# Running the expert only on the chosen patches: rows in patch order copied in DRAM, 128 slots gathered and scattered by indirect DMA, program unrolled

### Which function is being tuned?

```python
v = _gn(x)                                     # group norm, 32 groups of 4 channels
pooled = v.reshape(b, c, gh, p, gw, p).mean(axis=(3, 5))
r1 = silu(bn(conv2d(pooled, rw1), rg1, rb1))   # 128 -> 32
scores = sigmoid(conv2d(r1, rw2) + rbias2).reshape(b, 576)
top_vals, top_idx = top_k(scores, 144)
sel = patches[top_idx]                         # (b*144, 128, 4, 4)
y = pixel_unshuffle(sel, 2)                    # 512 channels, 2 x 2
y = silu(bn(conv2d(y, ew1), eg1, eb1))         # 512 -> 64
y = silu(bn(conv2d(y, dww, groups=64, pad=1), dwg, dwb))   # 3 x 3, depthwise
y = bn(conv2d(y, ew2), eg2, eb2)               # 64 -> 512
refined = pixel_shuffle(y, 2) * top_vals
delta = zeros.at[top_idx].set(refined)         # back to the image's layout
out = x + delta
```

### What was edited?

The input is passed twice, once as before and once with one row of 2048 values (8 KB) per patch, and the output has that second layout as well; the turning is outside the kernel. Every image is still loaded for the patch sums (now all on VectorE) and the squares, but the output comes from a copy of the patch rows from DRAM to DRAM, on the queue of the loads. From the ranks the kernel makes one-hot rows, and matmuls against the patch numbers and scores give the list of chosen rows. 8 x 144 = 1152 chosen patches fill 9 tiles of 128 slots. For each tile GpSimd gathers 128 rows by an indirect DMA; TensorE transposes them, ScalarE normalises them out of PSUM, the expert runs on 256 columns, and conv2 gives its result with slots on partitions. VectorE multiplies by the coefficient and adds it to the gathered rows, and GpSimd scatters these over the copied ones. The loops are unrolled, and the extra matmuls on ones are gone. Tile n-1 is worked on while image n is ranked. Cut to its core:

```diff
-        def _(sp):                      # loads, stores of the added-to chunks
+            def copy_chunk(n, q):
+                r = slice(n * NP + q * CH_ROWS, n * NP + (q + 1) * CH_ROWS)
+                sp.dma_start(out[r, :], patches[r, :]).then_inc(copied[n][q], 16)
...
+            for n in range(B):
+                if n + 3 == SLOTS - 1:
+                    sp.wait_ge(weights_ready, 1)
+                if SLOTS <= n + 3 < B:
+                    sp.wait_ge(square_done, (n + 4 - SLOTS) * PIECES)
+                    sp.wait_ge(piece_pooled, (n + 4 - SLOTS) * PIECES)
                 for q in range(CHUNKS):
+                    if n + 3 < B:
+                        load_chunk(n + 3, q)
+                    copy_chunk(n, q)
...
+            def gather(m):
+                pool.wait_ge(index_ready, m + 1)
+                if m >= SELS:
+                    pool.wait_ge(scattered[m - SELS], 16)
+                nc.gpsimd.indirect_dma_start(out=sel[m % SELS][:, :], out_offset=None, in_=patches,
+                                             in_offset=IndirectOffsetOnAxis(ap=index[:, m:m + 1], axis=0)).then_inc(gathered[m], 16)
+
+            def scatter(m):
+                pool.wait_ge(refined, 2 * m + 2)
+                for n in (m - 1, m):
+                    if 0 <= n < B:
+                        for q in range(CHUNKS):
+                            pool.wait_ge(copied[n][q], 16)
+                nc.gpsimd.indirect_dma_start(out=out, out_offset=IndirectOffsetOnAxis(ap=index[:, m:m + 1], axis=0),
+                                             in_=sel[m % SELS][:, :], in_offset=None).then_inc(scattered[m], 16)
...
+            for n in range(B):
+                rstd_of(n)
+                gather(n)
+                if n:
+                    scatter(n - 1)
+            gather(B)
+            scatter(B - 1)
+            scatter(B)
...
+            def normalise_turned(m, j):             # ScalarE
+                act.wait_ge(turned_ps, 2 * m + j + 1)
+                cut = min(TILE, (TOPK * m) % TILE if m < B else TILE)
+                for n, part in ((m - 1, slice(0, cut)), (m, slice(cut, TILE))):
+                    if part.start < part.stop:
+                        done = nc.scalar.activation(
+                            sel_t[:, :, :, j, part].rearrange("c r i s -> c i r s"),
+                            pairs[:, j, :, :].rearrange("c i (r s) -> c i r s", r=4)[:, :, :, part],
+                            ACT.Identity, scale=rstd[:, n:n + 1], bias=shift[:, n:n + 1])
+                done.then_inc(turned_read, 1)
...
+            for n in range(B + 1):                  # ScalarE
+                if n < B:
+                    if n + 1 < B:
+                        square(n + 1, 0)
+                    router(n)
+                    if n + 1 < B:
+                        square(n + 1, 1)
+                    scores(n)
+                if n:
+                    normalise_turned(n - 1, 0)
+                    normalise_turned(n - 1, 1)
+                if n + 1 < B:
+                    square(n + 1, 2)
+                if n:
+                    hidden1(n - 1)
+                if n + 1 < B:
+                    square(n + 1, 3)
+                if n:
+                    hidden2(n - 1)
+                if n + 1 < B:
+                    square(n + 1, 4)
+                    square(n + 1, 5)
+                    channel_sums(n + 1)
...
+            for n in range(B):                      # VectorE
+                mean(n)
+                if n + 1 < B:
+                    pool_piece(n + 1, 0)
+                variance(n)
+                if n + 1 < B:
+                    first_mean(n + 1)
+                router_weights(n)
...
+                if n + 1 < B:
+                    pool_piece(n + 1, 1)
+                router_bias(n)
+                if n + 1 < B:
+                    pool_piece(n + 1, 2)
+                own_scores(n)
+                compare(n, range(0, NRB))
+                places(n)
+                if n + 1 < B:
+                    pool_piece(n + 1, 3)
+                indices(n)
+                if n:
+                    refine(n - 1, 0)
+                    refine(n - 1, 1)
+                if n + 1 < B:
+                    pool_piece(n + 1, 4)
+                    pool_piece(n + 1, 5)
+            for m in (B - 1, B):
+                refine(m, 0)
+                refine(m, 1)
...
+            def turn(m, j):                         # TensorE
+                if j == 0:
+                    pe.wait_ge(gathered[m], 16)
+                if m:
+                    pe.wait_ge(refined, 2 * m - 1 + j)
+                v = sel[m % SELS][:, :].rearrange("s (i j r c) -> s i j r c", i=2, j=2, r=4)
+                for i in range(2):
+                    for r in range(4):
+                        done = nc.tensor.transpose(pairs[:, j, i, TILE * r:TILE * r + TILE], v[:, i, j, r, :], s_at("ident"))
+                done.then_inc(turned_ps, 1)
...
+            def conv2(m, j):
+                pe.wait_ge(h2_ready, m + 1)
+                pe.wait_ge(turned_read, 2 * m + j + 1)
+                for i in range(2):
+                    half = slice(HID * i, HID * i + HID)
+                    nc.tensor.matmul(pairs[:, j, i, :], ones[half, :], b2[half, :], start=True, stop=False)
+                for i in range(2):
+                    half = slice(HID * i, HID * i + HID)
+                    done = nc.tensor.matmul(pairs[:, j, i, :], h2[half, j, :], w2[half, :], start=False, stop=True)
+                done.then_inc(refined_ps, 1)
...
-            pe.wait_ge(ones_set, 1)
-            pe.wait_ge(first[PIECES - 2], 16)
-            warm(10)
...
+            for n in range(B + 1):
+                if n < B:
+                    mean(n)
+                    variance(n)
+                    router(n)
+                    logits(n)
+                if n:
+                    turn(n - 1, 0)
+                    turn(n - 1, 1)
+                if n < B:
+                    own_scores(n)
...
+                if n:
+                    conv1(n - 1)
+                    depthwise(n - 1)
+                    conv2(n - 1, 0)
+                    conv2(n - 1, 1)
+                if n < B:
+                    find(n)
+            turn(B, 0)
+            turn(B, 1)
+            conv1(B)
+            depthwise(B)
+            conv2(B, 0)
+            conv2(B, 1)
```

More of the change, by code:

```diff
@@ L126, in build @@
         rank = sb("rank", [RB, NRB])
[L127 to L131, removed]
+        far = sb("far", [RB, NRB])
+        place = sb("place", [RB, NRB])
+        onehot = sb("onehot", [RB, NRB, 2 * TILE])
+        carried = sb("carried", [TILE, 2])
+        index = sb("index", [TILE, TILES], mybir.dt.int32)
+        coef = sb("coef", [TILE, TILES])
+        sel = [sb(f"sel{s}", [TILE, ROW]) for s in range(SELS)]
+        sel_t = sb("sel_t", [C, 4, 2, 2, TILE])
+        h1 = sb("h1", [C, 2, TILE])
+        h2 = sb("h2", [C, 2, TILE])
         pairs = ps("pairs", [C, 2, 2, 512])
@@ L136, in build @@
         misc = ps("misc", [C, 2, 512])
-        MEAN, BIAS = misc[:, 1, 480:481], misc[:, 1, 481:482]
+        rows = misc[:, :, 0:NH]
+        MEAN = misc[:, 1, 480:481]
         VAR = misc[:, 1, 482:482 + PIECES + 2]
+        BIAS_R = misc[:, 1, 490:491]
         OWN = misc[:, 1, 492:492 + NRB]
[L140 to L145, removed]
+        FOUND = [misc[:, 1, 500 + 2 * m:502 + 2 * m] for m in range(2)]
+        small_in, wide_in = sem("small_in"), sem("wide_in")
         first = [sem(f"first{p}") for p in range(PIECES)]
-        load = [[sem(f"load{s}_{q}") for q in range(CHUNKS)] for s in range(SLOTS)]
-        store = [[sem(f"store{s}_{q}") for q in range(CHUNKS)] for s in range(SLOTS)]
-        scales_done = sem("scales_done")
[L150 to L154, removed]
-        taps_done = sem("taps_done")
[L156 to L161, removed]
+        load = [[sem(f"load{n}_{q}") for q in range(CHUNKS)] for n in range(B)]
+        copied = [[sem(f"copied{n}_{q}") for q in range(CHUNKS)] for n in range(B)]
+        gathered = [sem(f"gathered{m}") for m in range(TILES)]
+        scattered = [sem(f"scattered{m}") for m in range(TILES)]
+        constants_set = sem("constants_set")
+        order_set = sem("order_set")
+        b2_hi = sem("b2_hi")
+        weights_ready = sem("weights_ready")
+        scales_done = sem("scales_done")
+        taps_done = sem("taps_done")
+        piece_pooled = sem("piece_pooled")
+        first_sum_ready = sem("first_sum_ready")
+        first_ready = sem("first_ready")
+        square_done = sem("square_done")
         sums_ready = sem("sums_ready")
@@ L205, in s_at, with piece_in @@
             return small[:, S_AT[name]]
[L207 to L224, removed]
         def vcol(n):
             return small[:, n:n + 1]
+        ids = s_at("ids").rearrange("p (n g v) -> p n g v", n=B, g=NRB)
+        def piece_in(eng, n, p):
+            if n == 0:
+                eng.wait_ge(first[p], 16)
```

(139 more changed lines are left out.)

538 lines of the change are left out of this document (160 added, 378 removed).

### Where does the old version spend its time?

The page is one execution under the profiler, slowest core; times in us unless marked ns, Lnnn a source line. Parts: engine busy times, 40 slices in busy tenths (PEclk is TensorE's granted clock), DMA queues, the critical chain, the costliest instruction groups (busy, mean ns, idle before and its releaser), DMA issues.

```text
span 287.0 us, 4517 instructions
## 1 busy us (share of the span) xinstructions
PE 246.5 (86%) x1368; PEld 178.4 (62%) x1368; DVE 233.5 (81%) x418; ACT 188.8 (66%) x267; POOL 148.9 (52%) x132
## 2 busy tenths in 40 slices
PE   0285949899989998999989998999899999999972
PEld 0032418487667758677748766775867786777761
DVE  4979497979886998879897989799887978797772
ACT  2945768689649984888568864998388846532420
POOL 0069980999079934996099907993499100000000
PEclk9999897999999999999999999999999999999997
DMA  7999979355799298948799599813522552253569
GB/s 277 422 434 423 427 273 419 140 219 202 295 377 432 99 356 291 419 171 322 309 385 397 175 320 372 358 82 137 219 120 99 219 219 110 110 219 164 219 216 277
DMA packets 15389, 76.94 MB, mean 268 GB/s; under 512 B 912, under 2 KB 9104, under 8 KB 10128
## 3 DMA queue, kind: packets, MB, share of 16 engines
q1 hardware_dynamic: 15376, 76.79, 68.0%
HBM read 39.03 MB, written 37.75 MB: 268 GB/s over the span
## 4 chain that ended last, share of the span: by engine, by line
POOL 44%; issue 23%; PE 15%; DVE 8%; ACT 4%; DMA 3%; POOLq 1%; SPq 1%; DVEq 0%; ACTq 0%
POOL sum L298 22%; POOL sum L300 12%; POOL sum L302 6%; DMA x<-in_x 3%; PE hid L755 3%; POOL pooled L304 3%; PE pairs L784 3%; DVE x L582 2%; DVE beaten L537 2%; PE pairs L786 2%; PE pairs L785 2%; PE pairs L792 2%; PE hid L768 1%; DVE h_p L572 1%; POOL rstd L312 1%
## 5 line engine op out<-in xcount | busy, mean ns | idle before, releaser
L582 DVE TENSOR_TENSOR x<-pairs,x 128x768 f32<-128x768 f32 x96 | 91.2, 962 | 11.6 <-PE pairs L786 10.7
L365 ACT ACTIVATE junk<-x,neg_first 128x1536 uint8<-128x1536 f32 x48 | 75.2, 1567 | 7.9 <-DVE neg_first L488 7.7
L784 PE MATMUL pairs<-coef_p,b 128*128 128x384 f32 x192 | 67.8, 353 | 8.9 <-DVE h_p L572 4.6
L755 PE MATMUL hid<-x,w_img 128*64 128x384 f32 x384 | 72.3, 517 | 0.0
L298 POOL TENSOR_TENSOR sum<-x 128x768 f32<-128x768 f32 (+1 forms) x28 | 71.7, 2562 | 0.0
L785 PE MATMUL pairs<-h_p,w_hi 128*128 128x384 f32 x192 | 65.1, 339 | 0.0
L786 PE MATMUL pairs<-h_p,w_lo 128*128 128x384 f32 x192 | 64.7, 337 | 0.0
L784 PEld LDWEIGHTS pairs<-coef_p,b 128*128 128x128 f32 x192 | 36.2, 188 | 25.9 <-issue 13.9
L755 PEld LDWEIGHTS hid<-x,w_img 128*64 128x64 f32 x384 | 26.0, 137 | 36.1 <-issue 36.0
L300 POOL TENSOR_TENSOR sum<-sum 128x384 f32<-128x384 f32 (+1 forms) x28 | 39.2, 1399 | 2.2
L312 POOL TENSOR_TENSOR rstd<-var_eps,minus_half 128x1 f32<-128x1 f32 x8 | 4.8, 602 | 65.2 <-DVE var_eps L509 65.2
(11 more groups left out here) (71 smaller groups left out, 243.3 us busy)
## 6 DMA issues: line engine op xcount, KB each, us to landing
x<-in_x SPq DMA_DIRECT2D x21, 1536.0 KB, 10.4
out_x<-x SPq DMA_DIRECT2D x20, 1536.0 KB, 5.2
out_x<-x SPq DMA_DIRECT2D x8, 768.0 KB, 4.2
x<-in_x SPq DMA_DIRECT2D x6, 768.0 KB, 7.8
x<-in_wide SPq DMA_DIRECT2D x1, 768.0 KB, 13.2
small<-in_small SPq DMA_DIRECT2D x1, 488.0 KB, 11.8
```

What stands on the lines that cost most here:

```text
L365: nc.scalar.activation(junk[:, p % 2, :], X[n_slot][:, p * PC_PIX:(p + 1) * PC_PIX], ACT.Square, bias=neg_first[:, :], accum_out=squares[: ...
L582: nc.vector.tensor_tensor(v, o, v, ALU.add).then_inc(evac, 1)
L755: done = nc.tensor.matmul(hid[HID * i:HID * i + HID, 0, 0:CH_N], w1_img[:, s % 2, r * HID:(r + 1) * HID], v[:, i, r // 2, r % 2], start=r ...
L784: nc.tensor.matmul(o, b2[:, 2 * a + b, :], c, start=True, stop=False)
```

### How long did it take before?

| | before |
|---|---|
| median of 3 runs | 288.77 us (288.7 to 290.44) |
| profiled execution | 288.75 us, span 287.0 us |
| TensorE matmul | 246.5 us busy (86%) |
| VectorE | 233.5 us busy (81%) |
| ScalarE | 188.8 us busy (66%) |
| GpSimd | 148.9 us busy (52%) |
| HBM | 39.03 MB read, 37.75 MB written, 268 GB/s over the span |
| mean granted TensorE clock | 0.982 |

### What was expected?

One serial chain per image through in-order queues was taken to bound the kernel: head about 52 us, six periods of 35 to 262, last list 16, two tiles in series about 42, sum 320 us, range 292 to 356.

### Did it help?

The kernel now needs 8.8% more time.

| | before | after |
|---|---|---|
| median | 288.78 us (288.7 to 290.44, 4 runs) | 315.47 us (312.54 to 328.33, 4 runs) |
| ratio | | 1.0877, 95% interval 1.0799 to 1.0955 |
| profiled execution | 288.75 us, span 287.0 us | 316.26 us, span 314.5 us |
| TensorE matmul busy | 246.5 us | 153.9 us |
| VectorE busy | 233.5 us | 169.6 us |

Every engine is busy for less time, and the kernel is 9% slower.

What follows compares the result with a forecast made beforehand.

Steps and rivals of the forecast that it cites:

- the list: List of chosen rows in each image's serial chain: 2.5 us; the last image's list 16 us after the six periods.
- two patch sums: Last two patch sums, behind the refinement in the chain, ahead of the next image's statistics: 1.75 us each, 3.5 together.
- the head: Image 0's statistics and ranking, weights and first patch sums between, until image 1's logits are done: about 52 us.
- the tail: Behind the last list, two tiles in series: gather 5, two expert passes of 15, last scatter 6, about 42 us.
- router to logits: Chain term for the stretch from router to logits, after variance and rstd: 3.2 us.
- the handoffs: Some 25 handoffs along each image's chain: 2 us together.
- conv1: Chain term in the expert's tile: 8 matmuls on 256 columns, 1.9 us (2.9 on 384).
- table load and hidden1: Chain term in the expert's tile, between conv1 and depthwise: 1.8 us.
- The whole period: One image's serial chain: 32.5 us of terms plus lowered clock, put at 35 us; six such periods bring 262 us.
- the clock term: TensorE idles for most of the chain, so part runs at 1.2 GHz, adding 2 to 6 us an image.
- The sum of the bytes: DMA traffic of 94 MB, 240 us at the earlier rate; no engine expected to bound the kernel.
- The other side: Clock stays high, normalise and conv2 overlap better: period 27 us, tail 30, time 268 us; faster had chance 0.12.

### Why was the prediction right, and which of its terms were not?

**The main cause.** The change took work off engines, but not latency off the path. A period here is the time from one image's inverse deviation to the next one's. Before, TensorE was busy for 29.1 us of each period of 31.0 us. With the expert on a quarter of the patches it is busy for 17.9 us, and the period is 32.1 us all the same, because an image's statistics, router, ranking and list of chosen rows now run one behind another, with the expert's tile and two patch sums of the next image wedged into the same in-order queues. Two runs show it. With the copy from DRAM to DRAM left out, 39% of the bytes, the period stayed at 32.2 us (304.9 us for the kernel in its profiled execution) although the DMA engines were idle for about half of the span. With the two patch sums moved ahead of the wait for the list as well, which leaves out no further work, the period was 29.0 us and the kernel took 282.1 us, 0.977 of the kernel before. Even with the whole expert left out and all transfers kept, the period was 27.4 us, and no engine waited for a transfer in it.

**Slower, by the size forecast.** Forecast were 320 us, in a range of 292 to 356; measured are 315.5. The points along the way were: image 1's logits done at 52 us (57.8 in the trace), image 7's logits at 262 (262.6), its list at 278 (279), the end at 320 (314.5). That they agree so well is in part luck: the head took 6 us more than forecast, the six periods 5 less and the tail 6.5 less.

**Most terms of the chain held.** From rows of the kernel before, table load and two score passes were put at 2.8 us (2.8 measured), normalise at 2.6 (2.7), the list at 2.5 (2.66 at the higher clock), refinement at 2.4 (2.4), two patch sums at 3.5 (3.4), channel sums and mean at 2.2 (2.0), patch sum and deviation at 2.7 (2.7). Three did not, in the usual period of 32.1 us: router to logits took 4.1 us where 3.2 were put, with the handoffs counted apart; conv1 took 3.3 us where 1.9 were put, since it ran partly at the lower clock (1.95 at the higher); and table load and hidden1, put at 1.8, cost 0.6, because the table was loaded beside conv1. The whole period was put at 35 us; its mean from image 1 to image 7 is 34.15.

**That mean has another composition than forecast.** The prediction took 32.5 us as the length at the full clock and counted on 2 to 6 us of lowered clock on top, 2.5 in its sum. The length with its lowered stretches is 32.2 (the mean with the copies left out, at a granted clock of 0.766). Matmuls on ones in TensorE's waits raised the granted clock from 0.745 to 0.863, shortened a usual period from 32.1 to 31.4 us and the single one of 35.8 by 4.4, and took 1.8 us off the mean. So the length at a high clock was put at least 1 us too long, and the clock term above what the fillers gave back, though they did not bring the clock to its full level everywhere. A term that the prediction left out made up for it: TensorE's waits for gathered rows, 1.5 us of the mean (8.7 / 6).

**Late gathers were missing.** The sum of the bytes was used only to show that the DMA engines do not set the pace, which was right. But they are full until 212 us with loads and copies issued far ahead (copies land 59 us after their issue), and a gather of 1 MB issued into that takes 12.9 us in the median and 22.2 at most, against 5.6 and 11.2 us with the copies gone. One period grew to 39.8 us, with a wait of 7.3 us for gathered rows in it. Leaving the copies out took 11.9 us off the six periods, 8.7 of them such waits. They also cap what a shorter chain can give: with the two patch sums moved and the copies kept, the waits grew to 28.0 us and the kernel took 303.0 us. The Trainium skill (DMA: Bandwidth & Descriptors, Queues, rings and completion order) says that each DMA engine takes turns between the queues it has work for, packet by packet. By that rule the gather would not stand behind the whole backlog but share the engines with it; as an estimate, with packets of 7.3 KB in its queue and 14.4 KB in the other (MB over packets on the page), it would get a third of 425 GB/s and need 7.4 us for its 1.05 MB. The trace agrees that gathers are slowed, but 12.9 and 22.2 us are more than that rule gives.

**Head and tail.** The head was 6 us longer than forecast: image 0's list came at 45.1 us and image 1's logits 12.7 us later; one part is image 0's list, which took 4.70 us where 2.5 had been put for a list; the rest was not split. The tail behind the last list took 35.5 us where 42 were forecast: the two tiles do stand in series, but their expert passes with refinement took 13.2 and 11.8 us rather than 15 each, at the higher clock for the most part (0.87 in the mean).

**The other side.** The strongest way to a faster kernel was said to be a period of 27 us with a tail of 30. The first half of it is within reach, but mainly by other means than those given (a high clock and more overlap): by the order on VectorE and gathers that land in time. With all bytes moved, the sums ahead of the list and the copies held back until the gather had landed, the kernel's last two periods were 27.3 and 26.4 us, and it took 296.6 us, because its first periods were 38.0 and 34.1, with waits of 10.1 and 6.1 us for gathered rows. The clock had a part as well: with the sums moved and the copies left out, periods without such a wait were 29.9 and 28.9 us at a granted clock of 0.61 and 0.62, and 28.1 at 0.68.

**What stays open.** How much of the 22 us of the latest gather is volume and how much the order of issues was not separated: holding copies back made gathers 3.5 us faster in the median. Between 5 and 6 us of what moving the sums should have given with the copies left out are not accounted for. And no run shows that TensorE's work set the period of the kernel before; it is read from its 29.1 busy us of 31.0.

### What carries over to other kernels?

When a change takes away work, first ask whether the engine that loses it set the period, and then add up the longest path through the in-order queues of the new program; here each engine was under two thirds busy and the kernel slower. In such a program the cheapest gain is the order: move work that needs nothing from the awaited result ahead of the wait. Before trusting that a small indirect transfer is hidden, look at what bulk transfers will be in flight when it is issued, and time it there rather than alone.

### What did the runs show of the hardware?

A gather of 128 rows of 8 KB needed 5.6 us in the median from issue to landing with the copies left out, and up to 22.2 us beside a backlog of copies; a scatter, 5.6 us and up to 35.1. The issue of either held GpSimd for 1.0 us. The copy from DRAM to DRAM ran together with loads and gathers at 414 to 428 GB/s between 54 and 154 us, each byte counted once, so it was hardly slower than loads alone in the head (423 to 428).

Short matmuls suffer from the lowered clock as much as long ones. The list's 10 float32 matmuls with two columns each took 2.66 us at the higher level (granted clock 1.00 over the list) and 4.70 at the lower (0.50), and the weight loads were busy for 2.52 and 4.56 us of that. A longer one, conv1's 8 matmuls on 256 columns, took 1.95 us at the higher level and 3.30 with a granted clock of 0.58 over it.

A recorded clock of 1.00 has to be checked against durations. The list of image 0 took 4.70 us in every kernel with the change, and in the run without the expert every image's list took 4.67 or 4.70, and over all of these the trace gives a granted clock of 1.00; the page of that run has no clock row, and its mean of 1.000 does not show the higher level.
